# Two neighbouring convolution tiles share one product: five products in place of six

## The edit

A layer's tile t needs tiles 2t, 2t+1, 2t+2 of the layer before with weights w0, w1, w2, and tile t+1 needs 2t+2, 2t+3, 2t+4. With a_r for tile r,

```diff
-SLOTS = [(1, 0), (1, 1), (1, 2), (2, 2), (1, 3), (1, 4), (2, 3), (1, 5), (4, 0), (1, 6), (1, 7), (7, 0),
-         (2, 0), (3, 0), (2, 1), (6, 0), (3, 1), (5, 0)]
+UNITS = [(1, 0), (2, 0), (2, 2), (4, 0), (6, 0), (1, 2), (1, 4), (1, 6), (3, 0), (5, 0), (7, 0)]
...
+LAST = [[(2, 0), (2, 2), (4, 0), (6, 0)], [(3, 0), (5, 0), (7, 0)], [(4, 0), (6, 0)], [(5, 0), (7, 0)],
+        [(6, 0)], [(7, 0)]]
+PAIRED = 3
...
-DEPTH = 5
+DEPTH = 4
+ATT_AT = {5: 0, 6: 1, 7: 2, 8: 3, 9: 4, 10: 5, 0: 6, 1: 7, 2: 8}
+L0_AFTER = {5: 0, 6: 1, 7: 2, 8: 3}
+PREP_AFTER = {1: "psum", 2: "pbc"}
...
+    for u, unit in enumerate(UNITS):
+        k = UNIT_AT.index(u)
+        before = [x for x in range(k - 2, k) if UNIT_AT[x % NS] == (u - 1) % NU and (x >= 0 or not first)]
+        sums = []
+        for x in before:
+            sums.append(("colsum", x))
+            if (x + 1) % BATCH == 0:
+                sums.append(("newton", x // BATCH))
+        att = [("att", ATT_AT[u])] if u in ATT_AT and not (first and ATT_AT[u] >= LATE_ATT) else []
+        if u == 0 and with_next:
+            out.append(("zmm", 0))
+        if unit[0] <= PAIRED:
+            out += [("odd", k), ("mid", k), ("even", k)] + sums
+            if k >= LAG or not first:
+                out.append(("bcast", k - LAG))
+            out += att + [("second", k)]
+            if u in PREP_AFTER and with_next:
+                out.append((PREP_AFTER[u], 0))
+            if k + 1 >= LAG or not first:
+                out.append(("bcast", k + 1 - LAG))
+            if u in L0_AFTER and with_next:
+                out.append(("l0", L0_AFTER[u]))
+                out += [("l0_gelu", n) for n in range(GROUPS * L0_AFTER[u], GROUPS * (L0_AFTER[u] + 1))]
+        else:
+            out += att + sums
+            if k >= LAG or not first:
+                out.append(("bcast", k - LAG))
+            out.append(("single", k))
...
-        ps_l = psum("ps_l", [P, 3, 512])
+        ps_c = psum("ps_c", [P, 512])
+        ps_w = psum("ps_w", [P, 2, 512])
...
+        def tile(layer, r):
+            src = {1: act0, 2: act1, 3: act2}[layer]
+            R = {1: 16, 2: 8, 3: 4}[layer]
+            return src[:, r % R, :, r // R:r // R + Q]
...
+            def differences(i, k):
+                layer, t = slot_of(k)
...
+                if not isinstance(i, int) or i * NS + pairs_at[-1] >= 0:
+                    pool_e.wait_ge(y_ready, i * NS + pairs_at[-1] + 2)
...
+                for a in range(2):
+                    nc.gpsimd.tensor_tensor(wide(diff[:, at_d, a, :]), tile(layer, 2 * t + 4 * a), tile(layer, 2 * t + 2),
+                                            ALU.subtract).then_inc(diff_ready, 1)
...
+            def share(i, k):
+                act.wait_ge(shared_ready, i * (NP // 2) + added_before(k) // 2 + 1)
+                if not (isinstance(i, int) and i * NP + added_before(k) == 0):
+                    act.wait_ge(added, i * NP + added_before(k))
+                nc.scalar.activation(shared, ps_c[:, 0:N], ACT.Identity).then_inc(c_done, 1)
             def squares(i, k):
                 T = i * NS + k
-                n = SPREAD.get(slot_of(k)[0], N)
-                act.wait_ge(y_ready, T + 1)
-                nc.scalar.activation(sq[:, k % 2, 0:n], ps_y[:, k % 2, 0:n], ACT.Square).then_inc(sq_done, 1)
-                act.wait_ge(norm_done, T + 1)
-                nc.scalar.activation(ycp[:, k % YCOPIES, 0:n], ps_y[:, k % 2, 0:n], ACT.Identity).then_inc(ycopy_done, 1)
+                layer, _ = slot_of(k)
+                n = SPREAD.get(layer, N)
+                if layer > PAIRED:
+                    act.wait_ge(y_ready, T + 1)
+                    act.wait_ge(norm_done, T + 1)
+                    nc.scalar.activation(ycp[:, k % YCOPIES, 0:n], ps_c[:, 0:n], ACT.Identity).then_inc(c_done, 1)
+                    act.wait_ge(c_done, i * NU + unit_at(k) + 1)
+                else:
+                    act.wait_ge(added, i * NP + added_before(k) + 1)
+                if not (isinstance(T, int) and T < 2):
+                    act.wait_ge(summed, T - 1)
+                nc.scalar.activation(sq[:, k % 2, 0:n], ycp[:, k % YCOPIES, 0:n], ACT.Square).then_inc(sq_done, 1)
...
-                                    ALU.subtract).then_inc(w_center, 1)
+            link(nc.vector.tensor_tensor(wcv[:], wcv[:], wmean[:].unsqueeze(2).to_broadcast([P, NTAP, C]), ALU.subtract))
+            by_tap = wcv[:, 0:3 * PAIRED, :].rearrange("p (l t) c -> p l t c", t=3)
+            nc.vector.tensor_tensor(wmid, by_tap[:, :, 0, :], by_tap[:, :, 2, :], ALU.add).then_inc(w_center, 1)
...
+            def add_shared(i, k, first):
+                dve.wait_ge(y_ready, i * NS + k + 1)
+                dve.wait_ge(c_done, i * NU + unit_at(k) + 1)
+                dve.wait_ge(norm_done, i * NS + k + 1)
+                nc.vector.tensor_tensor(ycp[:, k % YCOPIES, :], ps_y[:, 0 if first else 1, 0:N], shared,
+                                        ALU.add).then_inc(added, 1)
             def normalise(i, k):
                 T = i * NS + k
-                n = SPREAD.get(slot_of(k)[0], N)
+                layer, _ = slot_of(k)
+                n = SPREAD.get(layer, N)
                 dve.wait_ge(bcast_ready, T + 1)
                 dve.wait_ge(gelu_done, T + 1)
-                dve.wait_ge(ycopy_done, T + 3)
+                if layer > PAIRED:
+                    dve.wait_ge(c_done, i * NU + unit_at(k) + 1)
+                else:
+                    dve.wait_ge(added, i * NP + added_before(k) + 1)
...
+            def odd(i, k):
                 layer, t = slot_of(k)
-                if layer == 1:
-                    last = max((2 * t + d - 1) % RES0 for d in range(3))
-                    pe.wait_ge(l0_gelu, i * RES0 + last + 1)
-                    return
-                sources = {2: [(2 * t + d) % 8 for d in range(3)], 3: [(2 * t + d) % 4 for d in range(3)], 4: [0, 1]}
-                last = max(made(layer - 1, x, k) for x in sources.get(layer, [0]))
+                need(i, layer, 2 * t + 1, k)
+                if not isinstance(i, int) or i * NP + added_before(k) > 0:
+                    pe.wait_ge(added, i * NP + added_before(k) - 1)
+                product(ps_y[:, 0, 0:N], wcv[:, TAP0[layer] + 1, :], tile(layer, 2 * t + 1), True, False)
+            def middle(i, k, evicted):
+                layer, t = slot_of(k)
+                need(i, layer, 2 * t + 2, k)
+                c_free(i, k, evicted)
+                product(ps_c[:, 0:N], wmid[:, layer - 1, :], tile(layer, 2 * t + 2), True, True).then_inc(shared_ready, 1)
+            def c_free(i, k, evicted):
+                if not isinstance(i, int) or i * NU + unit_at(k) > 0:
+                    pe.wait_ge(c_done, i * NU + unit_at(k))
+                pe.wait_ge(l0_gelu, evicted)
+            def even(i, k):
+                layer, t = slot_of(k)
+                pe.wait_ge(diff_ready, i * NP + added_before(k) + 1)
+                product(ps_y[:, 0, 0:N], wcv[:, TAP0[layer], :], wide(diff[:, diff_place(k), 0, :]),
+                        False, True).then_inc(y_ready, 1)
+            def second(i, k):
+                layer, t = slot_of(k)
+                need(i, layer, 2 * t + 3, k)
+                if not isinstance(i, int) or i * NP + added_before(k) > 0:
+                    pe.wait_ge(added, i * NP + added_before(k))
+                product(ps_y[:, 1, 0:N], wcv[:, TAP0[layer] + 1, :], tile(layer, 2 * t + 3), True, False)
+                pe.wait_ge(diff_ready, i * NP + added_before(k) + 2)
+                product(ps_y[:, 1, 0:N], wcv[:, TAP0[layer] + 2, :], wide(diff[:, diff_place(k), 1, :]),
+                        False, True).then_inc(y_ready, 1)
...
+                for x, (t, a) in enumerate(rows):
+                    ins = product(ps_c[:, 0:n], wcv[:, TAP0[layer] + t, :], a, x == 0, x == len(rows) - 1)
+                ins.then_inc(y_ready, 1)
```

More of the change, by code:

```diff
@@ L65 @@
 NB = NS // BATCH
-DEPTH = 5
+DEPTH = 4
 YCOPIES = 9
 ATT = 9
+ATT_AT = {5: 0, 6: 1, 7: 2, 8: 3, 9: 4, 10: 5, 0: 6, 1: 7, 2: 8}
+LATE_ATT = 6
 GROUPS = 4
[L74 to L81, removed]
+L0_AFTER = {5: 0, 6: 1, 7: 2, 8: 3}
+PREP_AFTER = {1: "psum", 2: "pbc"}
 def tile_of(n):
@@ L87, in tile_of, with order @@
     return (n + 1) % RES0, g // 2, 2 * q + g % 2, q
-def order(first, last, with_next):
+def order(first, with_next):
     out = []
[L93 to L105, removed]
-    return out
+    for u, unit in enumerate(UNITS):
[26 more added lines that the diff above has]
+            out.append(("single", k))
+    return out
@@ L109, in finish_order, with unit_steps @@
+def unit_steps(k):
+    return [(what, k) for what in ("odd", "mid", "even", "second")] if slot_of(k)[0] <= PAIRED else [("single", k)]
 def finish_order():
[L111 to L115, removed]
@@ L133, in finish_order @@
-    return out + [("att", (5, k)) for k in range(ATT)]
+    a = NS
+    out = [("bcast", a - 8), ("bcast", a - 7), ("colsum", a - 1), ("newton", NB - 1), ("att", (0, 6))]
```

(132 more changed lines are left out.)

226 lines of the change are left out of this document (126 added, 100 removed).

## The program it belongs to

```python
CONVS = [(128, 10, 5)] + [(128, 3, 2)] * 4 + [(128, 2, 2)] * 2   # channels, taps, stride
h = x[:, None, :]                                                # (64, 1, 20000)
for w, g, b, s in zip(conv_ws, ln_gs, ln_bs, strides):
    h = _conv1d(h, w, s)
    h = jnp.swapaxes(h, -2, -1)
    h = _fp32_layernorm(h, g, b)
    h = jnp.swapaxes(h, -2, -1)
    h = jax.nn.gelu(h, approximate=False)
h = jnp.swapaxes(h, 1, 2)
out = _fp32_layernorm(h, fln_g, fln_b) @ proj_w + proj_b
...
h = out + attention(layernorm(h))
h = h + ffn(layernorm(h))        # two mixtures of four experts, routed by softmax
```

## The kernel as it stood

| | |
|---|---|
| time, median of 3 (lowest to highest) | 3061.35 us (3060.84 to 3062.22) |
| the profiled execution: its time, its span | 3063.12 us, 3061.3 us |
| TensorE matmul busy (share of the span) | 2741.0 us (90%) |
| TensorE weight load busy | 1536.7 us (50%) |
| ScalarE busy | 1453.0 us (47%) |
| VectorE busy | 1312.3 us (43%) |
| GpSimd busy | 181.0 us (6%) |
| granted TensorE clock, mean | 0.946 |

### Profiler output for the unedited kernel

The page is one execution under the profiler, slowest core; times in us unless marked ns, Lnnn a source line. Parts: engine busy times, 40 slices in busy tenths (PEclk is TensorE's granted clock), DMA queues, the critical chain, the costliest instruction groups (busy, mean ns, idle before and its releaser), DMA issues.

```text
span 3061.3 us, 51156 instructions
## 1 busy us (share of the span) xinstructions
PE 2741.0 (90%) x16516; PEld 1536.7 (50%) x16517; DVE 1312.3 (43%) x3802; ACT 1453.0 (47%) x2667; POOL 181.0 (6%) x216
## 2 busy tenths in 40 slices
PE   4999999999999999999999999999999863599970
PEld 2444444444444444444444444444444432589970
DVE  2444444444444444444444444444444444463341
ACT  1455555555555555555555555555555320123320
POOL 1000000000000000000000000000000000303412
PEclk8999999999999999999999999999999865699995
DMA  4000000000000000000000000000000003212212
GB/s 124 5 5 6 6 5 4 4 4 4 4 4 4 4 4 4 4 4 4 4 4 4 4 4 4 4 5 6 6 0 1 1 0 110 81 37 79 81 45 67
DMA packets 59427, 57.63 MB, mean 19 GB/s; under 512 B 12504, under 2 KB 55352, under 8 KB 59264
## 3 DMA queue, kind: packets, MB, share of 16 engines
q1 hardware_dynamic: 53248, 44.59, 5.3%
q0 software_dynamic: 6144, 12.59, 1.4%
HBM read 35.61 MB, written 21.53 MB: 19 GB/s over the span
## 4 chain that ended last, share of the span: by engine, by line
issue 83%; PE 10%; POOL 2%; DVE 1%; SPq 1%; DMA 1%; POOLq 0%; DVEq 0%; ACT 0%
PE ps_r L1271 2%; PE ps_l L1271 2%; PE ps_l L1261 1%; PE ps_l L1262 1%; PE ps_y L1261 1%; PE ps_y L1262 1%; POOL pool L514 1%; POOL trs L486 1%; SPq L424 0%; DMA pool<-in_w 0%; PE ps_a L1235 0%; SPq L425 0%; PE ps_v L1251 0%; POOL pool L475 0%; PE ps_v L1252 0%
## 5 line engine op out<-in xcount | busy, mean ns | idle before, releaser
L1123 PE MATMUL ps_y<-pool 128*128 128x500 f32 (+2 forms) x3264 | 1557.7, 587 | 13.5 <-ACT pool L561 10.6
L561 ACT ACTIVATE pool<-pool,aff_sb 128x500 f32<-128x500 f32 (+2 forms) x555 | 428.3, 772 | 890.2 <-DVE pool L759 890.1
L1123 PEld LDWEIGHTS ps_y<-pool 128*128 128x128 f32 x3264 | 542.1, 191 | 522.4 <-issue 461.7
L759 DVE TENSOR_TENSOR pool<-pool,ps_r 128x500 f32<-128x500 f32 (+1 forms) x591 | 360.5, 610 | 836.5 <-PE ps_r L1148 832.8
L549 ACT ACTIVATE pool<-ps_y 128x500 f32<-128x500 f32 (+1 forms) x591 | 308.8, 523 | 73.2 <-PE ps_y L1123 73.2
L1148 PEld LDWEIGHTS ps_r<-parts,select_sb 128*128 128x128 bf16 x2364 | 169.7, 97 | 288.5 <-issue 271.4
L551 ACT ACTIVATE pool<-ps_y 128x500 f32<-128x500 f32 (+1 forms) x591 | 313.5, 530 | 0.0
L542 ACT ACTIVATE pool<-ps_l,aff_sb 128x500 f32<-128x500 f32 x384 | 281.1, 772 | 0.0
L1137 PE MATMUL ps_v<-pool,mean_sb 128*32 128x125 f32 (+2 forms) x4728 | 234.8, 270 | 23.7 <-ACT pool L549 23.7
L1148 PE MATMUL ps_r<-parts,select_sb 128*128 128x125 bf16 (+2 forms) x2364 | 215.4, 213 | 13.8 <-DVE parts L748 8.3
L486 POOL TENSOR_TENSOR trs<-tv,mhalf 128x1 f32<-128x1 f32 x74 | 40.7, 550 | 2514.9 <-DVE tv L686 2514.9
(11 more groups left out here) (224 smaller groups left out, 2843.0 us busy)
## 6 DMA issues: line engine op xcount, KB each, us to landing
pool<-in_xt SPq DMA_DIRECT2D x480, 19.5 KB
xs_dram<-zrow SPq DMA_DIRECT2D x31, 192.0 KB, 2.8
pool<-xs_dram SPq DMA_DIRECT2D x62, 96.0 KB
pool<-in_w SPq DMA_DIRECT2D x8, 576.0 KB
yc_dram<-pool SPq DMA_DIRECT2D x34, 96.0 KB
pool<-in_w SPq DMA_DIRECT2D x8, 384.0 KB
out_dram<-h SPq DMA_DIRECT2D x8, 372.0 KB
yu_dram<-pool SPq DMA_DIRECT2D x28, 96.0 KB
```

What stands on the lines that cost most here:

```text
L561: nc.scalar.activation(dst, src, ACT.Identity if layer == 7 else ACT.Gelu, bias=aff_sb[:, 1, layer:layer + 1], scale=aff_sb[:, 0, layer:la ...
L759: nc.vector.tensor_tensor(nrm[:, k % 2, 0:n], ycp[:, k % YCOPIES, 0:n], ps_r[:, 0:n], ALU.mult).then_inc(norm_done, 1)
L1123: last = mm(ps_y[:, k % 2, 0:n].rearrange("p (b q) -> p b q", b=2), wcv[:, TAP0[layer] + tap, :], rows[tap], start=(tap == 0), stop=(tap = ...
```

## Timing with the edit

New time over old: 1.2177, so slower.

The changed kernel takes 3728.47 us (median of 4 runs, 3723.05 to 3729.99); beside it the kernel before took 3061.1 us. The ratio is 1.2177, with a 95% interval of 1.2156 to 1.2198: 667 us slower. The profiled execution has a span of 3726.2 us.

What follows compares the result with a forecast made beforehand. The prediction took TensorE to bound the kernel, busy 391 of 400 us in the loop. Removed products, added waits and a shorter end gave 3061 - 188 + 70 - 13 = 2930 us, range 2870 to 2990.

Steps and rivals of the forecast that it cites:

- What is removed: TensorE in the loop, layers one to three: seven products of 0.84 us fewer, 5.9 us per pair, 188 us in all.
- 14 subtractions fit: GpSimd in the loop: one 0.55 us operation every 36 us, so 14 subtractions of one to two microseconds fit.
- the coarser units: In-order TensorE in the loop: waits from coarser units give back 2.2 us per pair, 70 us in all.
- Its parts, 1.5, 0.5 and 0.5: Lone-tile column sums wait 1.5 us after layer four, 0.5 after five; gelu, difference and even-product chains may add 0.5.
- VectorE's additions in the chain: VectorE in the loop: 14 additions like the 0.67 us normalisation, 9.4 us per pair; it stays far from full.
- The rival: ScalarE's in-order chain outruns the units: 8 us of waits per pair, ending near 3115 us; slower 0.05.
- The finish: End of kernel: one attention pass fewer saves 20 us, longer paired steps return a third: 13 us less.
- The period before: Loop before the change: 44 gram-product records in 800 us, four per pair, mean 72.7 us per pair.

## Afterwards

### Why the prediction was wrong

The change was forecast to bring 3061 us down to 2930; it took 3728.47. Two causes of about equal size made the loss, each shown by taking it away alone, and each made dearer by TensorE's clock. **GpSimd's subtractions hold up VectorE**: with them reduced to one column, the changed kernel took 3360.62 us, 368 less. (TensorE's direct wait for a difference goes with them, 1.1 of the 6.3 us of waits per pair that this took away; the hold by itself is shown in the kernel before, which took 137 us more with subtractions that nothing waits for.) **The new order of units makes TensorE wait**: with four kinds of items moved in the list that all engines follow (Newton chains and layer-zero preparation behind a broadcast, attention links and column sums behind a lone tile) and nothing left out, it took 3386.21 us, 342 less. With the moves, and with subtractions and additions left out, it took 2986.9 us, 742 less; that is close to the sum of 342 and the 418 that leaving out both gave (3310.66 us).

| kernel | us | period, us per pair | TensorE's waits per pair | clock, 800 to 1600 us |
|---|---|---|---|---|
| before | 3061.1 | 73.4 | 1.7 | 1.00 |
| before, with 14 unused subtractions per pair on GpSimd | 3199.38 | 77.8 | 3.2 | 0.96 |
| after | 3728.47 | 95.6 | 20.8 | 0.88 |
| after, no additions | 3600.86 | 91.5 | 18.3 | 0.89 |
| after, no subtractions | 3360.62 | 83.6 | 14.5 | 0.93 |
| after, no subtractions and no additions | 3310.66 | 82.7 | 13.3 | 0.93 |
| after, order repaired, nothing left out | 3386.21 | 84.5 | 14.4 | 0.93 |
| after, order repaired, no subtractions and no additions | 2986.9 | 71.4 | 6.7 | 0.99 |

(Periods from the starts of one product over three to five pairs; over 28 pairs they come out within 0.5 us of these. Waits are the totals of 800 us, scaled to the period.)

- **What is removed: right.** Seven products of 0.84 us fewer per pair, 5.9 us. The trace has 2820 recorded passes of the convolutions' products in place of 3264: 222 products fewer, which is 7 × 32 = 224 less the two that the new finish adds. A product takes what it took, at the same clock. And the saving can be had: with the order repaired and without subtractions and additions the kernel ends below the one before.
- **That GpSimd has one 0.55 us operation every 36 us, so that 14 subtractions fit: this step failed.** They do fit: 1.25 us each, inside the estimate of one to two, 17.5 us of a period of 95.6. But the step asked only whether GpSimd had time, not what it shares. While a subtraction runs, VectorE operations with two inputs in SBUF, and some with one, wait for its end: 225 ns became 1156, 379 became 1286. That is 5.9 us of VectorE per pair, in the attention's layer norm and in layer zero's inverse square roots, just where TensorE's next broadcast or bank stands behind VectorE. The Trainium skill states this in "SBUF — State Buffer", section "Who interferes with whom": VectorE shares its second pair of SBUF ports with GpSimd, whoever takes it first keeps it for the whole instruction, and an operation of VectorE with at most one SBUF input, outside the 2-port modes, isn't touched; copies and TENSOR_SCALAR can enter those modes where their operands allow it. This trace agrees: the addition and the multiplication, which read one input from PSUM, stay at 676 and 667 ns, and the delayed ones end one by one with GpSimd's subtractions. GpSimd's own order makes the meeting certain for the layer norm: it makes the power that the layer norm waits for, and a subtraction starts right behind it. In the kernel before with unused subtractions none starts there, and the same operation keeps its 379 ns.
- **That the coarser units give back 2.2 us of waits per pair: this step failed by a factor of nine.** (Its parts, 1.5, 0.5 and 0.5, add up to 2.5.) TensorE's waits rose by 19.1 us per pair, from 1.7 to 20.8. The one wait that was worked out, a column sum right behind a tile that is a unit by itself (layers four to seven), is there, 2.4 us long where 1.5 was expected. The others weren't looked for. A unit of two tiles has two broadcasts into one bank, and a Newton chain or the layer-zero preparation stood between one multiplication and the next on VectorE: 8.4 us per pair (70.1 of 800), which fell to 9.0 of 800 with the order repaired. Layer zero's gelus now sit in the banks that the next shared product and the next attention link need at once: 4.0 and 3.5 us per pair. In the old order a slot has one broadcast, and a pair's 18 slots take 73.4 us, 4.1 each in the mean.
- **The clock was not in the sum at all.** It was 1.00 throughout the loop before, at waits of up to 0.6 us, and the sum took that as given. In the loop after it is found at half, 1.2 in place of 2.4 GHz, after each wait of 2.4 us and of 3.3 to 3.8 us, and its mean is 0.88. Of the 22.2 us per pair that were lost, 19.1 are waits and 5.9 were saved, so some 9 are left for work at half clock, as an estimate: 22.2 - 19.1 + 5.9. The kernel before with unused subtractions shows the same by itself: one more wait of 1.8 us cost 4.4.
- **VectorE's additions in the chain: a small part.** They were priced at 9.4 us of VectorE per pair and passed over, since VectorE "stays far from full". Letting ScalarE copy the sums in their place gave 128 us, and 50 us where the subtractions were gone too.
- **The rival had the right chain and a wrong size.** The shared eviction, the addition, the square and four gelus on ScalarE outrunning the units was named, at 8 us per pair and 3115 us (8 in place of 2.2 us), with 5 in 100 for a slower end. The waits for layer zero's gelus lie in that chain, at 7.5 us per pair (63.0 of 800), a third of all waits. But its additions were not what made them: without additions 6.6 us stayed, without subtractions 5.2, and without both 4.4.
- **The finish, the steps after the loop, was of no account.** What lies outside 32 periods is 667 us after (3726 - 32 × 95.6) and 712 before: shorter, as forecast, but by 45 us rather than 13. The period before was put at 72.7 us from a count of records; its starts give 73.4, and nothing hung on it.

Not tried: the repaired order with the additions and without the subtractions, each of the four moves by itself, and the differences on another engine. How much of the 324 us that the repaired, complete kernel still loses is GpSimd's hold, how much the additions, and how much the wait that the repair made is therefore known only in part (of 14.4 us of waits per pair 3.6 are for the difference, and 8.3 are for layer zero's gelus, where 2.9 stay without subtractions and additions).

### What to carry to other kernels

Work given to an idle engine is not free because that engine has time: ask what it shares with the engine on whose list the bottleneck waits, and price the other engine's operations beside it. Look also at what that engine does right after it releases the other one: here it started its own long operation just then. When steps are made coarser on in-order engines, go through the list and write down for each wait of the bottleneck what now stands between the awaited operation and its start; one saved product of 0.84 us is gone with one wait of a microsecond. And where TensorE runs at full clock while it hardly waits, price a new wait at more than its length: here 1.8 us of waiting cost 4.4.

### What the runs showed of the hardware

- A VectorE operation with two SBUF inputs that starts while a GpSimd subtraction runs waits for its end: 225 ns became 1156 to 1168 beside subtractions of 1249. TENSOR_SCALAR (379 to 1286, 195 to 1035 ns) and a copy (260 to 1182) are held as well, though they have one SBUF tensor. Operations with an input in PSUM are as long as before, also where they meet one (the addition 672 ns, 677 where it meets none). GpSimd's own subtraction isn't lengthened: 1249 ns in the mean here, 1243 in the kernel before with unused subtractions.
- TensorE's clock went to half after a single wait of 1.82 us in a stream that was otherwise dense, and it stayed there for some 7 us. In the kernel before, waits of up to 0.6 us left it at 1.00. The length of a wait alone doesn't settle it: in the changed kernel a product right behind a wait of 2.18 us and a broadcast still took 0.9 us.
